# Attention's constants issued from GpSimd's queue instead of SyncE's, in a macaron block of two mixture-of-experts layers

**Trace summary.** The page is one execution under the profiler, slowest core; times in us unless marked ns, Lnnn a source line. Parts: engine busy times, 40 slices in busy tenths (PEclk is TensorE's granted clock), DMA queues, the critical chain, the costliest instruction groups (busy, mean ns, idle before and its releaser), DMA issues.

```text
span 317.8 us, 4499 instructions
## 1 busy us (share of the span) xinstructions
PE 281.2 (88%) x1312; PEld 180.8 (57%) x1312; DVE 187.7 (59%) x564; ACT 149.0 (47%) x281; POOL 120.6 (38%) x108
## 2 busy tenths in 40 slices
PE   7689904989999996899699899979899999999995
PEld 3577702656676763455456646535666666766662
DVE  4669903794685446465755747771488496593330
ACT  4774504245135330467446646576454734623220
POOL 5500106990874909510430020100434635562640
PEclk9799975997999999799879879998999999999999
DMA  6702678611704768635634652106201702704511
GB/s 203 221 19 53 122 132 258 201 75 44 227 0 143 233 147 194 137 91 163 147 76 126 160 114 63 40 26 168 102 1 32 238 0 76 228 1 128 173 36 33
DMA packets 44588, 36.82 MB, mean 116 GB/s; under 512 B 19643, under 2 KB 33043, under 8 KB 44563
## 3 DMA queue, kind: packets, MB, share of 16 engines
q1 hardware_dynamic: 43283, 36.39, 41.8%
q10 hardware_dynamic: 1280, 0.13, 0.3%
HBM read 31.71 MB, written 4.84 MB: 115 GB/s over the span
## 4 chain that ended last, share of the span: by engine, by line
PE 55%; SPq 12%; issue 11%; DVE 8%; DMA 5%; ACT 4%; POOL 3%; ACTq 1%; DVEq 0%; POOLq 0%
PE pY L997 17%; PE pG L1055 4%; PE pY L1083 4%; SPq L366 4%; PE pU L1070 3%; PE pG L917 3%; PE pG L918 3%; PE pG L919 3%; PE pU L917 3%; PE pU L919 3%; PE pU L918 3%; DVE neg_max L802 3%; POOL ring L460 2%; SPq L369 2%; DMA comb_dram<-comb_t 2%
## 5 line engine op out<-in xcount | busy, mean ns | idle before, releaser
L460 POOL TENSOR_TENSOR ring<-ring,c_all 128x512 f32<-128x512 f32 x57 | 72.1, 1281 | 74.4 <-DVE ring L765 44.3
L997 PE MATMUL pY<-ring,wd_sb 128*128 128x512 f32 x128 | 66.7, 621 | 11.2 <-POOL ring L460 11.2
L765 DVE TENSOR_TENSOR ring<-ring,pU 128x512 f32<-128x512 f32 x64 | 43.7, 684 | 52.2 <-PE pU L919 40.9
L535 ACT ACTIVATE ring<-pG 128x512 f32<-128x512 f32 x64 | 38.0, 599 | 70.1 <-PE pG L919 69.7
L917 PE MATMUL pG<-xt_hi,wg_hi 128*128 128x512 f32 x72 | 49.4, 686 | 1.8 <-ACT ring L535 1.8
L571 ACT ACTIVATE probs<-pU 128x512 f32<-128x512 f32 x64 | 34.8, 598 | 33.5 <-PE pU L1070 32.9
L802 DVE TENSOR_REDUCE neg_max<-pG 128x8 fp32r<-128x768 f32 x32 | 30.6, 957 | 16.3 <-PE pG L1055 16.3
L997 PEld LDWEIGHTS pY<-ring,wd_sb 128*128 128x128 f32 x128 | 23.8, 195 | 21.4 <-issue 17.1
L445 POOL TENSOR_TENSOR rstd<-var_eps,half 128x4 f32<-128x4 f32 x8 | 8.1, 1016 | 70.9 <-DVE var_eps L669 70.8
L1055 PE MATMUL pG<-k_diag,q_rep 128*128 128x384 f32 x64 | 22.4, 434 | 8.3 <-DVE neg_max L802 8.1
L917 PE MATMUL pU<-xt_hi,wu_hi 128*128 128x512 f32 x72 | 29.0, 403 | 0.1
(11 more groups left out here) (133 smaller groups left out, 436.8 us busy)
## 6 DMA issues: line engine op xcount, KB each, us to landing
c_all<-comb_dram SPq DMA_DIRECT2D x64, 256.0 KB, 4.4
q_stage<-q_dram SPq DMA_DIRECT2D x16, 192.0 KB
q_t<-q_dram SPq DMA_DIRECT2D x16, 192.0 KB
k_diag<-k_dram SPq DMA_DIRECT2D x32, 72.0 KB
q_dram<-q_hi SPq DMA_DIRECT2D x8, 256.0 KB, 3.9
q_t<-qrows_dram SPq DMA_DIRECT2D x2, 576.0 KB
X<-x SPq DMA_DIRECT2D x4, 256.0 KB, 4.4
q_dram<-q_lo SPq DMA_DIRECT2D x4, 256.0 KB, 4.1
```

Of the source, the lines that this page charges most:

```text
L460: pool.tensor_tensor(ring_at(n), ring_at(n), c_all[:, n % CH], ALU.mult)\
L535: act.activation(ring_at(n), pG[:, n % 2], ACT.Silu).then_inc(silu_done, 1)
L765: dve.tensor_tensor(ring_at(n), ring_at(n), pU[:, n % 2], ALU.mult).then_inc(gu_done, 1)
L997: pe.matmul(pY[:, u % 2], wd_sb[:, D * e:D * (e + 1)], ring_at(n), start=e == 0, stop=e == CH - 1)\
```

**Starting point.**

| | us |
|---|---|
| time, median of 2 runs | 318.41 (317.69 to 319.12) |
| profiled execution, its own time | 319.58 |
| profiled execution, its span | 317.8 |
| TensorE busy | 281.2 (88%) |
| VectorE busy | 187.7 (59%) |
| ScalarE busy | 149.0 (47%) |
| GpSimd busy | 120.6 (38%) |
| share of the chain that ended last: TensorE, SyncE's queue, issue | 55%, 12%, 11% |

**Computes.**

```python
# x: (4, 512, 128)
def moe(h):                                  # h: (2048, 128)
    scores = sigmoid(h @ gate_kernel)        # 16 experts in 4 groups
    choice = scores + gate_bias
    # the best 2 groups by the sum of their top 2, then the top 4 experts,
    # their weights normalised to a sum of 2.5
    combine = ...                            # (2048, 16)
    y = sum_e combine[:, e] * ((silu(h @ w_gate[e]) * (h @ w_up[e])) @ w_down[e])
    shared = (silu(h @ sw_gate) * (h @ sw_up)) @ sw_down
    return y + shared

x = x + 0.5 * moe(layernorm(x))
q, k, v = heads(layernorm(x))                # 16 query heads, one key and one value head
p = softmax(where(abs(i - j) <= 32, q @ k.T / sqrt(8), -1e30))
x = x + (p @ v) @ Wf.T + bf
x = x + 0.5 * moe(layernorm(x))
```

**Modification.** The constants of attention are issued by GpSimd, after its memsets and ahead of the list of slots, where they were issued by SyncE ahead of the first combine weights. The same transfers wait for the same semaphores. The four copies that fill the DRAM tables stay in SyncE's queue.

```diff
@@ SyncE
             sp.dma_start(mask32_dram, mask32_in).then_inc(rows_moved, 16)
-            sp.wait_ge(rows_moved, 4 * 16)
-            sp.wait_ge(pads_zeroed, 1)
-            k_all = k_dram.rearrange("u r t -> (u r) t")
-            sp.dma_start(windows(k_all, 0, 2, PAD + SEQ, PAD), zeros[:].rearrange("p (s k) -> p s k", s=2))\
-                .then_inc(pads_in, 16)
-            for kind, lo, hi in ((0, 0, 1), (1, 1, B64 - 1), (2, B64 - 1, B64)):
-                sp.dma_start(k_t[PARTS:KQ, lo:hi].bitcast(F32),
-                             krows_dram[:, kind:kind + 1].to_broadcast([KQ - PARTS, hi - lo, W64])).then_inc(rows_in, 16)
-            for h in range(2):
-                sp.dma_start(q_t[PARTS:KQ - 1, h].bitcast(F32).rearrange("p n (b q) -> p (n b) q", q=64),
-                             qrows_dram.unsqueeze(1).to_broadcast([KQ - 1 - PARTS, 2 * NH, 64])).then_inc(rows_in, 16)
-            sp.wait_ge(diag_zeroed, 2)
-            sp.dma_start(q_rep[4 * PARTS:P].bitcast(F32).rearrange("p h b c q -> p (h b c) q"),
-                         eye32_dram.unsqueeze(1).to_broadcast([32, 4 * B32, 32])).then_inc(rows_in, 16)
-            for h in range(2):
-                rows = k_diag[4 * PARTS:P, h].bitcast(F32).rearrange("p b j k -> p (b j) k")
...
-                sp.dma_start(rows[:, edge], mask32_dram[:, 2 * h:2 * h + 1].to_broadcast([32, 4, W32]))\
-                    .then_inc(rows_in, 16)
-                sp.dma_start(rows[:, inner], mask32_dram[:, 1:2].to_broadcast([32, 4 * (B32 // 2 - 1), W32]))\
-                    .then_inc(rows_in, 16)
             combine_weights(0)
@@ GpSimd
             pool.memset(v_one[:, :, :, HD:HD + 1], 1.0).then_inc(zeroed, 1)
+
+            pool.wait_ge(rows_moved, 4 * 16)
+            pool.wait_ge(pads_zeroed, 1)
...
+                pool.dma_start(k_t[PARTS:KQ, lo:hi].bitcast(F32),
+                             krows_dram[:, kind:kind + 1].to_broadcast([KQ - PARTS, hi - lo, W64])).then_inc(rows_in, 16)
...
+                pool.dma_start(rows[:, inner], mask32_dram[:, 1:2].to_broadcast([32, 4 * (B32 // 2 - 1), W32]))\
+                    .then_inc(rows_in, 16)
 
             for slot in TIMELINE:
```

More of the change, by code:

```diff
@@ L359, in _ @@
             sp.dma_start(mask32_dram, mask32_in).then_inc(rows_moved, 16)
-            sp.wait_ge(rows_moved, 4 * 16)
-            sp.wait_ge(pads_zeroed, 1)
-            k_all = k_dram.rearrange("u r t -> (u r) t")
-            sp.dma_start(windows(k_all, 0, 2, PAD + SEQ, PAD), zeros[:].rearrange("p (s k) -> p s k", s=2))\
-                .then_inc(pads_in, 16)
-            for kind, lo, hi in ((0, 0, 1), (1, 1, B64 - 1), (2, B64 - 1, B64)):
-                sp.dma_start(k_t[PARTS:KQ, lo:hi].bitcast(F32),
-                             krows_dram[:, kind:kind + 1].to_broadcast([KQ - PARTS, hi - lo, W64])).then_inc(rows_in, 16)
-            for h in range(2):
-                sp.dma_start(q_t[PARTS:KQ - 1, h].bitcast(F32).rearrange("p n (b q) -> p (n b) q", q=64),
-                             qrows_dram.unsqueeze(1).to_broadcast([KQ - 1 - PARTS, 2 * NH, 64])).then_inc(rows_in, 16)
-            sp.wait_ge(diag_zeroed, 2)
-            sp.dma_start(q_rep[4 * PARTS:P].bitcast(F32).rearrange("p h b c q -> p (h b c) q"),
-                         eye32_dram.unsqueeze(1).to_broadcast([32, 4 * B32, 32])).then_inc(rows_in, 16)
-            for h in range(2):
-                rows = k_diag[4 * PARTS:P, h].bitcast(F32).rearrange("p b j k -> p (b j) k")
-                edge = slice(0, 4) if h == 0 else slice(4 * (B32 // 2 - 1), 4 * B32 // 2)
-                inner = slice(4, 4 * B32 // 2) if h == 0 else slice(0, 4 * (B32 // 2 - 1))
-                sp.dma_start(rows[:, edge], mask32_dram[:, 2 * h:2 * h + 1].to_broadcast([32, 4, W32]))\
-                    .then_inc(rows_in, 16)
-                sp.dma_start(rows[:, inner], mask32_dram[:, 1:2].to_broadcast([32, 4 * (B32 // 2 - 1), W32]))\
-                    .then_inc(rows_in, 16)
             combine_weights(0)
@@ L485, in _ @@
             pool.memset(v_one[:, :, :, HD:HD + 1], 1.0).then_inc(zeroed, 1)
+            pool.wait_ge(rows_moved, 4 * 16)
+            pool.wait_ge(pads_zeroed, 1)
+            k_all = k_dram.rearrange("u r t -> (u r) t")
+            pool.dma_start(windows(k_all, 0, 2, PAD + SEQ, PAD), zeros[:].rearrange("p (s k) -> p s k", s=2))\
+                .then_inc(pads_in, 16)
+            for kind, lo, hi in ((0, 0, 1), (1, 1, B64 - 1), (2, B64 - 1, B64)):
+                pool.dma_start(k_t[PARTS:KQ, lo:hi].bitcast(F32),
+                             krows_dram[:, kind:kind + 1].to_broadcast([KQ - PARTS, hi - lo, W64])).then_inc(rows_in, 16)
+            for h in range(2):
+                pool.dma_start(q_t[PARTS:KQ - 1, h].bitcast(F32).rearrange("p n (b q) -> p (n b) q", q=64),
+                             qrows_dram.unsqueeze(1).to_broadcast([KQ - 1 - PARTS, 2 * NH, 64])).then_inc(rows_in, 16)
+            pool.wait_ge(diag_zeroed, 2)
+            pool.dma_start(q_rep[4 * PARTS:P].bitcast(F32).rearrange("p h b c q -> p (h b c) q"),
+                         eye32_dram.unsqueeze(1).to_broadcast([32, 4 * B32, 32])).then_inc(rows_in, 16)
+            for h in range(2):
+                rows = k_diag[4 * PARTS:P, h].bitcast(F32).rearrange("p b j k -> p (b j) k")
+                edge = slice(0, 4) if h == 0 else slice(4 * (B32 // 2 - 1), 4 * B32 // 2)
+                inner = slice(4, 4 * B32 // 2) if h == 0 else slice(0, 4 * (B32 // 2 - 1))
+                pool.dma_start(rows[:, edge], mask32_dram[:, 2 * h:2 * h + 1].to_broadcast([32, 4, W32]))\
+                    .then_inc(rows_in, 16)
+                pool.dma_start(rows[:, inner], mask32_dram[:, 1:2].to_broadcast([32, 4 * (B32 // 2 - 1), W32]))\
+                    .then_inc(rows_in, 16)
             for slot in TIMELINE:
```

**Effect.** The kernel now needs 3.4% more time.

The kernel became slower: 328.23 us (median of 11 runs) against 318.03 us for the kernel before; the ratio is 1.0345, with a 95% interval of 1.0272 to 1.0418. Medians are over all runs, whereas the ratios leave out the runs in a slower state that every version shows, so a ratio can differ a little from the quotient of the medians.

A forecast was written before the change was run, and what follows sets the result against it. SyncE's queue, held by the constants, was taken to bound the first 52 us; GpSimd free at about 42.4 us lets TensorE start at 49.0 instead of 51.7: 318.4 - 2.7 = 315.7, about 316 us, range 303 to 341 us.

The forecast's parts named there:

- what bounded the kernel: First 52 us: SyncE's queue, held by the constants from 15.58 to 42.49 us, delays the store of the first combine weights.
- an end of TensorE's wait: TensorE's wait for GpSimd's first multiply, 11.21 us before the change; removing it was the most to gain, hence 307 us.
- if the constants take GpSimd as long as they took SyncE, 26.9 us, it is free at about 42.4 us: GpSimd's transfers begin at about 15 us, ahead of the third unit's reciprocal root, which ran at 33.88 us before.
- the prediction's own rule: TensorE reaches its waiting point 6.6 us after GpSimd's root; GpSimd free by 34 us gains 11 us, at 45 us nothing.
- the gain of 2.7 us: TensorE starts at 49.0 instead of 51.7 us, so 318.4 us becomes 315.7, about 316 us.
- strongest way to slower: GpSimd works through the pieces itself for 50 us, free at 65 us; TensorE starts at 72 us, kernel about 339 us.
- TensorE starts 6.6 us after the root: From the third unit's reciprocal root on GpSimd to TensorE's waiting point: 40.5 - 33.9 = 6.6 us.
- costs one: Every us that GpSimd is free later than 45 us costs the kernel one us.
- the weights on chip at 35.9 us: First combine weights: written 28.1 us, plus 4.7 to the load and 3.1 to GpSimd's multiply, instead of 50.3 us.

**Why the prediction was wrong.**

**The cause of the measured outcome.** The kernel took 328.2 instead of 318.0 us, where 316 us had been forecast. GpSimd stood still for 20.66 us ahead of the ninth of its eleven transfers, so that the reciprocal root of the third unit's layer norm came at 48.35 instead of 33.88 us; and then its eight multiplies shut out VectorE's next instruction, the shift that follows from the root, for 9.76 us. Both lie on the path to TensorE, whose wait grew from 11.2 to 24.2 us. With one of the 73 rows of the constant k_t cut off into transfers of its own, all else on GpSimd as in the change, the first wait disappeared and the kernel took 308.8 us. With VectorE's shift put ahead of the multiplies and the first wait left, it took 321.1 us.

**Right: what bounded the kernel, and nearly what lifting it is worth.** The prediction said that SyncE's queue kept the first combine weights back and that an end of TensorE's wait would give 11 us, hence 307 us. Two kernels that lifted the hold took 308.8 us (constants on GpSimd, k_t cut; 7 to 10 us gained, by the ratio 0.9773 or the medians) and 305.4 us (constants on SyncE, k_t cut; 12 us gained).

**The step that failed first: "if the constants take GpSimd as long as they took SyncE, 26.9 us, it is free at about 42.4 us".** It was free at 48.35 us. By the prediction's own rule, TensorE's first down matmul 6.6 us after GpSimd is free, this alone turns the gain of 2.7 us into a loss of 3.2 us (48.35 + 6.6 = 54.95 against 51.72) and gives a kernel of about 321 us. The parts are different from what the sum took them for: GpSimd's own work is about 12 us for all eleven transfers, and 20.66 us are a wait that ended just after the eighth transfer had landed (45.8 us). The forecast's strongest way to slower, 50 us of GpSimd's own work on thousands of short pieces, did not occur: its queue moved all the constants in 1776 packets. That 328 us lies within the forecast's range of 303 to 341 us is owed to the price of this way, and is luck.

What held both queues is one transfer, k_t with 73 partitions: on GpSimd it moved at about 20 GB/s, and cut to 72 and 1 it landed in 3.0 instead of 10.8 us. That one DMA engine does all of it is inferred; the trace doesn't name engines. In SyncE's queue, from 16 to 28 us of the kernel before, the transfers took 0.07 of the 16 engines' time, that of 1.1 engines, which fits; in GpSimd's, from 22 to 26 us, of three, at much the same rate (24 against 20 GB/s), so there it stays open. The Trainium skill, "DMA: Bandwidth & Descriptors", section "Why a DMA increments its semaphore by 16 and not by 1", has a rule that fits: a transfer runs on the largest number of engines up to 16 that divides the outermost dimension of both its sides, and 73 is prime. The page also knows transfers from GpSimd that are spread in spite of this; the 10.8 us here are no sign of that. How k_t came to hold GpSimd until 46 us, when it had itself landed before 32 us, is not shown: a backlog on its engine, the larger number of packets (1776 against 1072 with the cut), and the loads of the weights, which had the engines from 38 us on, may each have a share.

**The step that failed with it: TensorE starts 6.6 us after the root, and every us that GpSimd is late "costs one".** In the change the first down matmul came 18.35 us after the root (48.35 to 66.70). Against the forecast of 49.0 us it was 17.7 us late: 6.0 us are GpSimd's, and 11.7 us were added behind the root, 9.6 us by the shift and 2.1 us by the clock. The 6.6 us had been read in a stretch in which GpSimd had nothing to do after the root, since the weights were still to come. With the weights early and GpSimd late, eight multiplies started 0.05 us ahead of the shift, and it waited 9.76 us for them; with a pause after the fourth it waited 4.88 us. The 2.1 us went to a slower clock: after its wait TensorE needed 6.1 us (60.57 to 66.70) for what had taken 4.0 us. From 36 to 40 us its granted clock was 1.00 (2.4 GHz), from 40 to 60 us, in which it ran nothing, it fell to 0.54 on average, and from 60 to 67 us it was 0.61, between the levels of 1.2 and 2.4 GHz.

With VectorE's shift put ahead of the multiplies, the kernel took the 321 us that the rule gives, but partly by luck. TensorE resumed 2.6 us after the root, as long after it as the same matmul had begun before the change, but the first down matmul came 9.6 us after it and not 6.6, for the same reason of the clock (0.55); a part was made up behind it.

**Off: the weights on chip at 35.9 us, "before TensorE has use for them at 40.5".** The sum took the weights' store and load at the durations of before, 4.7 + 3.1 us. With the constants' transfers under way the store alone kept the loads back 8.5 us (27.83 to 36.35), and the first load landed at 46.1 us. So the full gain was out of reach with the change as it is: with only the last four transfers put back into SyncE's queue, GpSimd was free in time, the weights still came at 46 us, and the kernel took 311.3 us. Even with k_t cut and GpSimd never held, the first multiply began at 42.13 us, and TensorE waited 1.6 us for it. From 28 to 36 us of the changed kernel the constants took 91 to 98% of the 16 engines' time, and the weights' store moved among them; in SyncE's queue alone, with k_t cut, store and loads were 4.3 us apart.

**What to carry to other kernels.**

Before moving a transfer that blocks a queue, look at why it blocks: with 73 partitions a 219 KB transfer crawled at 20 GB/s, and it held whichever queue it was put in; cutting off one row was worth 12 us where the move cost 10. The time of a compute engine that issues transfers is not free: when their queue backs up, the engine's arithmetic stands behind it in program order, here for 20.66 us. And when a delay lets two chains start from the same instruction, check which of them the next engine needs first, and issue that one ahead of the bulk work.

**Unexpected of the hardware.**

VectorE's shift on 128x4 elements, which takes 0.16 us alone, was shut out for eight GpSimd multiplies in a row (9.76 us), and for four (4.88 us) when they paused after the fourth. The Trainium skill, "SBUF — State Buffer", section "SBUF: two separate sides", says that VectorE with two SBUF inputs and GpSimd share a pair of ports as an exclusive lock, held for the whole instruction of whichever starts first. The trace agrees that VectorE waits, but it shows more than one instruction's worth. In the same trace the same instruction for the next unit, and another with two SBUF inputs, came among multiplies without a break and took only 0.78 and 1.32 us:

```profile
74.33 0.78 DVE L674 SCALAR_TENSOR_TENSOR shift<-mv,rstd 128x4 f32<-128x4 f32 x1
...
76.33 1.32 DVE L749 SCALAR_TENSOR_TENSOR r_w<-r_left,r_masked 128x64 f32<-128x64 f32 x1
```

The shift at 74.33 us ended with the multiply that was running when it began. So it is neither the instruction nor its shape that decides. Why one waits for all and another for one is open; the shift that waited for all began 0.05 us after the first multiply of its run, the two others 0.5 and 2.5 us after.

A transfer issued by GpSimd showed 0.5 to 3.5 us of GpSimd's own time (3.5 us for the large k_t transfer of 73 partitions, at most 0.85 us for one of 72; 2.87 us for two of 576 KB together), and GpSimd stood still as a whole engine once a new one didn't go through.
